# Moving z's normalisation on GpSimd, two diagonals and a sign operation in a fused Mamba and mixture-of-experts kernel

## The chip, the cores and the metric

The kernel runs on 8 cores of one Trainium2 chip, one launch. The metric is device microseconds of the slowest core. The cores do not talk to each other: core c takes 128 of the 256 tokens of batch element c // 2, and cores of the second half also work through the first 128 tokens (the history) to get the state they start from. All cores run the same program; a flag that is 0 or 1 multiplies the history's contribution.

## The reference, cut to what matters

```python
# x (4,256,256), ctx_1024 (4,256,128), z = _layernorm(x) with z[b, channel, token]
x = einsum('bld,ed->bel', ctx, in_proj_w)
x = silu(conv1d(x, 4 taps) + conv_b)                  # "u" in the kernel
dt_low, Bm, Cm = split(einsum('bdl,ed->bel', x, x_proj_w), [8, 24], axis=1)
dt = softplus(einsum('brl,dr->bdl', dt_low, dt_proj_w) + dt_proj_b)
A = -exp(A_log)                                       # (256, 16)
for t: state = state * exp(dt_t * A) + (dt_t * u_t) * B_t ; y_t = sum_n state * C_t
y = (y + D * u) * silu(z)
x = x + tanh(g_xattn) * y
# then: layernorm, router, top 8 of 32, softmax, 32 experts of 96 hidden units
x = x + tanh(g_ffn) * ffn(layernorm(x))
```

The layer norm that gives z runs over the last axis of x, 256 values; z then enters only through silu(z), which multiplies the scan's result.

## The kernel before

The work is written out by hand, one program for each engine, ordered by semaphores. Each engine works strictly in the order of its own program, and a wait holds everything behind it.

**Front part (to about 16 us).** TensorE projects the context into two halves of 128 channels (L802), VectorE and ScalarE apply the four taps (L590 to L598, L409, L411), GpSimd adds one partial sum (L321) and clears a buffer (memset, L323). ScalarE's tanh (L416) and VectorE's `gate_input` (L604) make u: one instruction for half 0, and two for half 1 (the first 128 tokens, then the last 128), each with two SBUF inputs, th and ch. GpSimd then builds the first step's diagonal matrix of A (L326) and the diagonals of D (L330), each by a product with the identity. TensorE multiplies u by the combined matrix to give dt's argument (L826, semaphore `v_ready`). VectorE takes statistics of x for z (`z_statistics`, bn_stats, L610, two instructions), clears the sign bit of the argument (L620, the sign operation), and ScalarE makes exp and log of it. VectorE's `softplus` (L629 to L638) finishes dt, once for the history and once for the own tokens. GpSimd splits a small matrix in four instructions meanwhile (L335 to L341).

**Start of the loop (16 to 19.5 us).** VectorE makes duT for the history (L673), GpSimd du for the own tokens (L355). VectorE's `drive(s)` (L646) multiplies du by B's rows; `drive(0)` waits for du. ScalarE makes the first step's decays in two halves (L480), and VectorE multiplies each half by duT (L680, inputs diagA and duT, both in SBUF, semaphore `ED_first`). TensorE's `states(0)` (L903) needs `drive(0)` and, for each half, its `ED_first`; it adds the state that the history leaves. VectorE finishes z's statistics with two bn_aggr (L686) and an addition of eps (L688, semaphore `z_var`).

**The loop, eight steps of two states.** ScalarE: own decays (L474), the history's exponentials `hist_decay(s)` (L468), exponentials of the diagonals (L427). GpSimd: `leave(s)` for s = 1 to 7 multiplies the history's decay matrices by duT (L346, semaphore `ED_ready`), and `add_pair` adds products (L350). TensorE: `states(s)` (L903), which waits for `drive(s)` and `leave(s)`, then `exponents(s+2)` (L886), `rows(s+2)` (L867) and `add_products` (L915). VectorE: `scan(s)` (L657), `product(s)` (L665), `drive(s+2)` (L646); `scan(s)` waits for `states(s)`. Between `leave(1)` and `leave(2)` GpSimd raises z's variance to the power of -1/2 (L363) and normalises z in two instructions (L366, `zn_ready`). zn is first read by ScalarE near the loop's end (L496).

**After the loop.** The scan's result is multiplied by silu(z), x is added, normalised and routed, and eight chunks of four experts follow. Their fp32 weights are split into a high part by ScalarE (L511) and low parts by GpSimd (L379, L386) and VectorE (L703, L709).

TensorE also runs matmuls of zeros that nothing reads (`keep_awake`, L793).

Of the kernel before, what the change touches and what calls it, by code (L numbers as in the profile page):

```python
# [11 lines left out]
ALU = mybir.AluOpType  # L12
# [6 lines left out]
T = B * L // CORES  # L19
DM = 128  # L20
H = 2
# [8 lines left out]
EPS = 1e-5  # L30
# [38 lines left out]
def build(nc, first, later, dt_w, sel, a_diag, xz, xr, w_gu, w_dn, out):  # L69
    with ExitStack() as stack:  # L70
        def sb(name, shape, dt=F32):
            return stack.enter_context(nc.sbuf_tensor(name, shape, dt))

        def sem(name):
            return stack.enter_context(nc.semaphore(name))
# [5 lines left out]
        xzs = sb("xzs", [P, H, L])  # L81
# [5 lines left out]
        minus_half = sb("minus_half", [P, H])  # L87
# [9 lines left out]
        st1 = sb("st1", [P, H, 6])  # L97
        mv1 = sb("mv1", [P, H, 2])
        rs1 = sb("rs1", [P, H])
        zn = sb("zn", [P, H, T])  # L100
# [71 lines left out]
        def c2(name, a=0, n=None):  # L172
            lo, hi = LATER[name]
            return pk2[:, lo + a:(hi if n is None else lo + a + n)]
# [51 lines left out]
        def down_low_made(c):  # L226
# [8 lines left out]
        zeros_set, ones_set, pow_set, e_zero, dA_zero = (  # L235
            sem("zeros_set"), sem("ones_set"), sem("pow_set"), sem("e_zero"), sem("dA_zero"))
# [6 lines left out]
        th_done, u_ready = sem("th_done"), sem("u_ready")  # L243
        z_stats, z_mean, z_var, z_rstd = sem("z_stats"), sem("z_mean"), sem("z_var"), sem("z_rstd")
        zn_ready, ez_done, ez_log, z_sigmoid, sz_ready, szT_psum, szT_ready = (
            sem("zn_ready"), sem("ez_done"), sem("ez_log"), sem("z_sigmoid"), sem("sz_ready"),
            sem("szT_psum"), sem("szT_ready"))
# [63 lines left out]
        @block.gpsimd  # L311
        def _(pool):
            nc.gpsimd.memset(zeros[:, :], 0.0).then_inc(zeros_set, 1)  # L313
            nc.gpsimd.memset(minus_half[:, :], -0.5).then_inc(pow_set, 1)
            nc.gpsimd.memset(eps[:, :], EPS).then_inc(eps_set, 1)
            nc.gpsimd.memset(ev[:, :, DI:].rearrange("p g o -> p (g o)"), 0.0).then_inc(e_zero, 1)
            nc.gpsimd.memset(dA[:, :, :, 0:1].rearrange("p n h o -> p (n h) o"), 0.0).then_inc(dA_zero, 1)

            pool.wait_ge(tap0_done, 1)
            pool.wait_ge(tap1_done, 1)  # L320
            nc.gpsimd.tensor_tensor(ch[:, 1, :], ch[:, 1, :], th[:, 1, :], ALU.add).then_inc(tap01_done, 1)  # L321

            nc.gpsimd.memset(Bz[:, :, :].rearrange("p n t -> p (n t)"), 0.0).then_inc(Bz_zero, 1)  # L323
            pool.wait_ge(later_in, 16)
            pool.wait_ge(A_ready, 1)
            nc.gpsimd.tensor_tensor(  # L326
                diagA[:, 0, :, :, :], ident.unsqueeze(1).unsqueeze(1).to_broadcast([P, H, PAIR, P]),
                Aneg[:, :].rearrange("p (h n) -> p h n", h=H)[:, :, 0:PAIR].unsqueeze(3).to_broadcast([P, H, PAIR, P]),
                ALU.mult).then_inc(diag_first, 1)
            nc.gpsimd.tensor_tensor(diagD[:, :, :], ident.unsqueeze(1).to_broadcast([P, H, P]),  # L330
                                    c2("D").unsqueeze(2).to_broadcast([P, H, P]), ALU.mult).then_inc(diagD_ready, 1)

            pool.wait_ge(bc_kept, 1)
            pool.wait_ge(bc_high, 1)
            nc.gpsimd.tensor_tensor(bcr[:, :], bcf[:, :], bc[:, :], ALU.subtract).then_inc(bc_split, 1)  # L335
            pool.wait_ge(bc_split, 1)
            nc.gpsimd.tensor_copy(bc[0:64, :], bcr[0:64, :]).then_inc(bc_split, 1)
            pool.wait_ge(bc_split, 2)
            nc.gpsimd.tensor_tensor(bcr[0:32, :], bcr[0:32, :], bc[0:32, :], ALU.subtract).then_inc(bc_split, 1)
            pool.wait_ge(bc_split, 3)  # L340
            nc.gpsimd.tensor_copy(bc[0:32, :], bcr[0:32, :]).then_inc(bc_split, 1)  # L341

            def leave(s):

                pool.wait_ge(ET_ready, s)
                nc.gpsimd.tensor_tensor(ET[:, s, :, :, :], ET[:, s, :, :, :], duT_pairs, ALU.mult).then_inc(ED_ready, 1)  # L346

            def add_pair(s):
                pool.wait_ge(prod_done, s + 1)
                nc.gpsimd.tensor_tensor(X[:, PAIR * s, :, :], X[:, PAIR * s, :, :], X[:, PAIR * s + 1, :, :],  # L350
                                        ALU.add).then_inc(paired, 1)

            pool.wait_ge(dt_ready, 2)
            pool.wait_ge(u_ready, H + 1)
            nc.gpsimd.tensor_tensor(du[:, :, :], dt[:, 1, :].rearrange("p (h t) -> p h t", h=H), u[:, :, T:L],  # L355
                                    ALU.mult).then_inc(du_ready, 1)
            pool.wait_ge(duT_ready, 1)
            for s in range(1, STEPS):
                leave(s)
                if s == 1:  # L360
                    pool.wait_ge(pow_set, 1)
                    pool.wait_ge(z_var, 1)
                    nc.gpsimd.tensor_tensor(rs1[:, :], mv1[:, :, 1], minus_half[:, :], ALU.pow).then_inc(z_rstd, 1)  # L363
                    pool.wait_ge(z_rstd, 1)
                    for h in range(H):
                        nc.gpsimd.tensor_scalar(zn[:, h, :], xzs[:, h, 0:T], mv1[:, h, 0:1], rs1[:, h:h + 1],  # L366
                                                ALU.subtract, ALU.mult).then_inc(zn_ready, 1)
                if 3 <= s < PAIRED + 2:
                    add_pair(s - 3)
            add_pair(PAIRED - 1)  # L370
            pool.wait_ge(z_sigmoid, 1)
            pool.wait_ge(zn_ready, H)
            nc.gpsimd.tensor_tensor(sz[:, :, :], zn[:, :, :], ez[:, :, :], ALU.mult).then_inc(sz_ready, 1)

            def split_low(c, w):

                pool.wait_ge(high_done, 2 * c + 1 + w)
                hi, lo = slot(c)[:, 0, w, :, :], slot(c)[:, 1, w, :, :]
                nc.gpsimd.tensor_tensor(lo.rearrange("p k c -> p (k c)"),  # L379
                                        wgu[:, c, w, :, :].rearrange("p k c -> p (k c)"),  # L380
                                        hi.rearrange("p k c -> p (k c)"),
                                        ALU.subtract).then_inc((low_gate, low_up_pool)[w], 1)

            def split_low_down(c):
                pool.wait_ge(high_down, c + 1 - WHOLE)
                nc.gpsimd.tensor_tensor(wd_parts(c)[:, 1, :, :], wd[:, c * CM:(c + 1) * CM, :], wd_parts(c)[:, 0, :, :],  # L386
                                        ALU.subtract).then_inc(low_down_pool, 1)

            split_low(0, 0)
            split_low(0, 1)  # L390
            for c in range(1, UP_ON_DVE):
                split_low(c, 0)
                split_low(c, 1)
            for c in range(UP_ON_DVE, CHUNKS):
                split_low(c, 0)
                if c - 2 < DOWN_ON_DVE:
                    split_low_down(c - 2)
            for c in range(CHUNKS - 2, DOWN_ON_DVE):
                split_low_down(c)
# [178 lines left out]
        def _(dve):  # L578
# [28 lines left out]
            def z_statistics(h):  # L607

                dve.wait_ge(xz_in, 16)
                nc.vector.bn_stats(st1[:, h, :], xzs[:, h, :]).then_inc(z_stats, 1)  # L610
# [4 lines left out]
            gate_input(1, slice(0, T))  # L615
            gate_input(1, slice(T, L))

            z_statistics(0)
            dve.wait_ge(v_ready, 1)
            nc.vector.tensor_scalar(ev[:, 0, 0:DI].bitcast(I32), pv[:, 0, :].bitcast(I32), SIGN_OFF, None,  # L620
                                    ALU.bitwise_and).then_inc(abs_hist, 1)
            z_statistics(1)

            def softplus(g):
# [36 lines left out]
            def product(s, first=0, n=PAIR):  # L661
# [10 lines left out]
            dve.wait_ge(dt_ready, 1)  # L672
            nc.vector.scalar_tensor_tensor(duT[:, :], puT, c1("flag"), dt[:, 0, :], ALU.mult,  # L673
                                           ALU.mult).then_inc(duT_ready, 1)
            dve.wait_ge(du_ready, 1)
            drive(0)
            dve.wait_ge(duT_ready, 1)
# [3 lines left out]
                                        duT[:, h * P:(h + 1) * P].unsqueeze(1).to_broadcast([P, PAIR, P]),  # L681
                                        ALU.mult).then_inc(ED_first, 1)
            drive(1)
            for h in range(H):
                dve.wait_ge(z_stats, h + 1)
                nc.vector.bn_aggr(mv1[:, h, :], st1[:, h, :]).then_inc(z_mean, 1)  # L686
            dve.wait_ge(z_mean, H)
            nc.vector.tensor_scalar(mv1[:, :, 1], mv1[:, :, 1], EPS, None, ALU.add).then_inc(z_var, 1)  # L688
            for s in range(STEPS):
                scan(s)  # L690
                if s + 1 < STEPS:
# [399 lines left out]
```

## Time and profile before

| | us |
|---|---|
| two timed executions | 79.0 and 78.55, median 78.78 |
| the profiled execution, its own time | 78.46 |
| its span, slowest core (core 1) | 76.7 |
| spans of the other cores | 75.5 to 76.6 |
| busy on core 1: TensorE / VectorE / ScalarE / GpSimd | 69.1 / 55.9 / 53.1 / 52.1 |

The span runs from the first to the last instruction of a core; the time holds 1.76 us more around it. In the timeline each row is: start in us, length in us, engine, line, operation, output<-inputs with their shapes, how many instructions are merged, and in brackets how long the engine was idle before and what released it. A merged row's length runs from the first start to the last end. The next instruction's start may lie up to 0.1 us ahead of the end of the one before it, as they overlap.

### The profile page before, as it was taken

The page shows a single profiled execution, that of the slowest core. Times are in us where ns is not written, and L with a number is a line of the kernel's source. Part 1 is how long each engine was busy: PE and PEld are TensorE (multiplying, and loading weights), DVE is VectorE, ACT ScalarE, POOL GpSimd, SP SyncE. Part 2 cuts the span into 40 slices and gives each one's busy share as a digit, 9 for nine tenths or more (in the row PEclk, how much of TensorE's full clock was granted, in tenths as well). Part 3 has the DMA queues.
Part 4 walks back from the last instruction along what each step waited for, and adds up shares of the span by engine and source line. Part 5 has one row for each costly group of instructions (what it writes and reads, how often), then busy time and mean ns, then how long its engine had stood idle before and what let it go on. Part 6 is the DMA issues. An engine that isn't in the chain of part 4 may idle for free. (4 is left out here: it accounts for less than half of the span.)

```text
span 76.7 us, 1333 instructions; the slowest of 8 cores (75.5 to 76.7 us)
## 1 busy us (share of the span) xinstructions
PE 69.1 (90%) x442; PEld 50.4 (66%) x442; DVE 55.9 (73%) x119; ACT 53.1 (69%) x109; POOL 52.1 (68%) x51
## 2 busy tenths in 40 slices
PE   5979999999985999999989879796999999999960
PEld 2448488678673889888975255364777768677740
DVE  0168928878989499899986557559983949899640
ACT  6245807739999599889984637999997984724200
POOL 2008921730799868788899999189999999993000
PEclk9999569999999999999999999999999999999999
DMA  1698999999999999999995000000000000000001
GB/s 14 147 153 265 339 286 300 342 327 311 378 359 329 302 365 327 385 311 306 314 349 205 3 0 0 0 0 0 0 0 9 0 0 0 0 0 0 0 0 68
DMA packets 2870, 12.45 MB, mean 162 GB/s; under 512 B 424, under 2 KB 936, under 8 KB 2480
## 3 DMA queue, kind: packets, MB, share of 16 engines
q1 hardware_dynamic: 2864, 12.38, 50.8%
q8 instruction: 3, 0.05, 0.2%
q14 instruction: 3, 0.02, 0.1%
HBM read 12.25 MB, written 0.13 MB: 161 GB/s over the span
## 5 line engine op out<-in xcount | busy, mean ns | idle before, releaser
L379 POOL TENSOR_TENSOR gate_up_parts<-wgu,gate_up_parts 128x768 f16<-128x768 f32 x9 | 14.5, 1642 | 2.3 <-ACT gate_up_parts L511 2.3
L346 POOL TENSOR_TENSOR diagA<-diagA,duT 128x512 f32<-128x512 f32 x7 | 8.9, 1271 | 5.4 <-ACT diagA L468 5.4
L657 DVE TENSOR_TENSOR_SCAN X<-dA,ps 128x512 f32<-128x512 f32 x8 | 9.7, 1216 | 1.8 <-ACT dA L474 1.1
L793 PE MATMUL ps<-zeros 128*128 128x512 bf16 x32 | 10.1, 450 | 0.9 <-POOL zeros L313 0.9
L474 ACT ACTIVATE dA<-dt,Aneg 128x127 f32<-128x127 f32 x32 | 10.1, 390 | 0.0
L903 PE MATMUL ps<-Bz,diagA 128*128 128x128 f32 x64 | 8.8, 280 | 1.1 <-POOL diagA L346 0.9
L763 DVE SCALAR_TENSOR_TENSOR hh<-ps,we,sg 128x96 f32<-128x96 f32 x32 | 7.9, 306 | 2.1 <-ACT sg L554 1.8
L903 PEld LDWEIGHTS ps<-Bz,diagA 128*128 128x128 f32 x64 | 7.8, 191 | 1.8 <-issue 1.4
L886 PE MATMUL ps<-diagA,tail 128*128 128x256 f32 x32 | 8.4, 391 | 0.5 <-ACT diagA L427 0.4
L386 POOL TENSOR_TENSOR dA<-wd,dA 128x768 f16<-128x768 f32 x3 | 7.1, 2365 | 0.0
L982 PE MATMUL ps<-gate_up_parts,xhi 128*128 128x384 f16 x20 | 6.5, 325 | 0.5 <-DVE xhi L729 0.5
L560 ACT ACTIVATE hT<-ps 128x384 f16<-128x384 f32 (+1 forms) x8 | 3.9, 493 | 4.1 <-PE ps L997 4.1
L886 PEld LDWEIGHTS ps<-diagA,tail 128*128 128x128 f32 x32 | 5.5, 190 | 1.8 <-ACT diagA L427 1.0
L983 PE MATMUL ps<-gate_up_parts,xhi 128*128 128x384 f16 x20 | 6.5, 326 | 0.0
L793 PEld LDWEIGHTS ps<-zeros 128*128 128x128 bf16 x32 | 3.2, 111 | 4.4 <-issue 1.5
L915 PE MATMUL ps<-pk,X 128*128 128x128 f32 x40 | 5.9, 281 | 0.2 <-DVE X L665 0.2
L511 ACT ACTIVATE gate_up_parts<-wgu 128x1536 f16<-128x1536 f32 x4 | 5.9, 1474 | 0.0
L646 DVE TENSOR_TENSOR ps<-du,ps 128x512 f32<-128x512 f32 x8 | 5.5, 690 | 0.4 <-POOL du L355 0.4
L665 DVE TENSOR_TENSOR X<-X,ps 128x512 f32<-128x512 f32 (+1 forms) x9 | 5.6, 626 | 0.3
L774 DVE TENSOR_TENSOR hT<-ps,hT 128x384 f16<-128x384 f32 x6 | 3.3, 552 | 3.1 <-ACT hT L560 3.1
L915 PEld LDWEIGHTS ps<-pk,X 128*128 128x128 f32 x40 | 5.0, 191 | 0.4 <-DVE X L665 0.4
L554 ACT ACTIVATE sg<-ps 128x384 f32<-128x384 f32 x8 | 3.9, 492 | 1.8 <-PE ps L988 1.2
(158 smaller groups left out, 159.2 us busy)
## 6 DMA issues: line engine op xcount, KB each, us to landing
wgu<-w_gu SPq DMA_DIRECT2D x8, 768.0 KB, 21.0
wd<-w_dn SPq DMA_DIRECT2D x2, 1536.0 KB, 23.3
diagA<-a_diag SPq DMA_DIRECT2D x1, 1024.0 KB, 9.6
diagA<-a_diag SPq DMA_DIRECT2D x1, 512.0 KB, 7.1
pk<-later SPq DMA_DIRECT2D x1, 257.0 KB, 5.3
xzs<-xz SPq DMA_DIRECT2D x1, 256.0 KB, 4.0
diagA<-a_diag SPq DMA_DIRECT2D x1, 256.0 KB, 5.6
pk<-first SPq DMA_DIRECT2D x1, 216.0 KB, 2.5
```

What stands on the lines that cost most here:

```text
L346: nc.gpsimd.tensor_tensor(ET[:, s, :, :, :], ET[:, s, :, :, :], duT_pairs, ALU.mult).then_inc(ED_ready, 1)
L379: nc.gpsimd.tensor_tensor(lo.rearrange("p k c -> p (k c)"), wgu[:, c, w, :, :].rearrange("p k c -> p (k c)"), hi.rearrange("p k c -> p (k ...
L386: nc.gpsimd.tensor_tensor(wd_parts(c)[:, 1, :, :], wd[:, c * CM:(c + 1) * CM, :], wd_parts(c)[:, 0, :, :], ALU.subtract).then_inc(low_down ...
L474: ins = nc.scalar.activation(dA[:, n, h, 1:], dt[:, 1, h * T + 1:(h + 1) * T], ACT.Exp, scale=Aneg[:, h * NS + n:h * NS + n + 1])
L657: nc.vector.tensor_tensor_scan(X[:, n, :, :].rearrange("p k h t -> p (k h t)"), dA[:, n, :, :].rearrange("p k h t -> p (k h t)"), drive_at ...
L763: ins = nc.vector.scalar_tensor_tensor(hh[:, c % 2, units], U(c)[:, units], we[:, n:n + 1], sg[:, c % 2, units], ALU.mult, ALU.mult)
L793: mm(ps[:, bank, :], zeros[:, :].to_broadcast([P, P]), zeros[:, :].to_broadcast([P, 512]), start=True, stop=True, skip_group_check=True)
L886: ins = mm(bank, tail[:, h, :], diagA[:, s, h, :, :].rearrange("p k d -> p (k d)"), start=True, stop=True)
L903: ins = mm(drive_at(s)[:, at:at + T], ET[:, s, h, k, :], Bz[:, PAIR * s + k, :], start=False, stop=True, skip_group_check=True)
L915: ins = mm(Y[:, h * P:(h + 1) * P], X[:, PAIR * s + k, h, :], ident[:, :], start=False, stop=True, skip_group_check=True)
L982: mm(bank, xhi[:, k, :], part[:, 0, w, k, :], start=(k == 0), stop=False)
L983: mm(bank, xhi[:, k, :], part[:, 1, w, k, :], start=False, stop=False)
```

## The change

Three edits. First, on GpSimd the power and the two normalisations of z move from between `leave(1)` and `leave(2)` to the place behind du and ahead of `leave(1)`; with them VectorE's two bn_aggr and the addition of eps move from behind `drive(1)` to behind duT, ahead of `drive(0)`. Second, GpSimd waits for all of u before it builds the diagonals. Third, VectorE's sign operation comes ahead of both statistics instead of between them.

```diff
             pool.wait_ge(later_in, 16)
             pool.wait_ge(A_ready, 1)
+            pool.wait_ge(u_ready, H + 1)
             nc.gpsimd.tensor_tensor(
                 diagA[:, 0, :, :, :], ...
                                     ALU.mult).then_inc(du_ready, 1)
+            pool.wait_ge(pow_set, 1)
+            pool.wait_ge(z_var, 1)
+            nc.gpsimd.tensor_tensor(rs1[:, :], mv1[:, :, 1], minus_half[:, :], ALU.pow).then_inc(z_rstd, 1)
+            pool.wait_ge(z_rstd, 1)
+            for h in range(H):
+                nc.gpsimd.tensor_scalar(zn[:, h, :], xzs[:, h, 0:T], mv1[:, h, 0:1], rs1[:, h:h + 1],
+                                        ALU.subtract, ALU.mult).then_inc(zn_ready, 1)
             pool.wait_ge(duT_ready, 1)
             for s in range(1, STEPS):
                 leave(s)
-                if s == 1:
-                    (the same lines)
...
-            z_statistics(0)
             dve.wait_ge(v_ready, 1)
             nc.vector.tensor_scalar(ev[:, 0, 0:DI].bitcast(I32), pv[:, 0, :].bitcast(I32), SIGN_OFF, None,
                                     ALU.bitwise_and).then_inc(abs_hist, 1)
+            z_statistics(0)
             z_statistics(1)
...
                                            ALU.mult).then_inc(duT_ready, 1)
+            for h in range(H):
+                dve.wait_ge(z_stats, h + 1)
+                nc.vector.bn_aggr(mv1[:, h, :], st1[:, h, :]).then_inc(z_mean, 1)
+            dve.wait_ge(z_mean, H)
+            nc.vector.tensor_scalar(mv1[:, :, 1], mv1[:, :, 1], EPS, None, ALU.add).then_inc(z_var, 1)
             dve.wait_ge(du_ready, 1)
             drive(0)
...
             drive(1)
...
             for s in range(STEPS):
```

## Rows read from the trace of the kernel before

**Rows 1.** The cores: span and mean granted TensorE clock.
```profile
core 1: 76.7 us, clock 0.978
core 4: 76.0 us, clock 1.000
```

**Rows 2.** The page, part 2: core 1's granted clock in 40 slices, tenths.
```profile
PEclk9999569999999999999999999999999999999999
```

**Rows 3.** Timeline of core 1, the front part, 8 to 13 us.
```profile
8.41 1.04 POOL L326 TENSOR_TENSOR diagA<-pk,Aneg 128x512 f32<-128x512 f32 x1
...
9.70 1.60 PE L826 MATMUL ps<-WcT,u 128*128 128x256 f32 x4
...
11.34 0.42 DVE L620 TENSOR_SCALAR ev<-ps 128x256 int32<-128x256 int32 x1 [1.41 <-PE ps L826]
11.69 0.42 DVE L610 BATCH_NORM_STATS2 st<-xzs 128x6 f32<-128x256 f32 x1
...
12.25 0.29 DVE L629 TENSOR_SCALAR wv<-ev 128x256 f32<-128x256 f32 x1 [0.15 <-ACT ev L439]
```

**Rows 4.** By source line (ns min/median/max), and timeline, VectorE beside GpSimd.
```profile
L604 DVE SCALAR_TENSOR_TENSOR u<-th,ch x3: 293/415/1162, 7.7 to 8.4; 128x128 f32<-128x128 f32 x2, 128x256 f32<-128x256 f32 x1
...
14.71 0.28 POOL L341 CAST bc<-bcr 32x128 bf16<-32x128 f32 x1
14.74 0.54 DVE L634 SCALAR_TENSOR_TENSOR rest<-wv,rest 128x256 f32<-128x256 f32 x1
...
L709 DVE TENSOR_TENSOR X<-wd,X x2: 1026/1666/2305, 65.9 to 69.5; 128x768 f16<-128x768 f32 x2
```

**Rows 5.** Timeline of core 1, start of the loop, 15.7 to 19.5 us.
```profile
15.79 0.48 DVE L673 SCALAR_TENSOR_TENSOR duT<-ps,pk,dt 128x256 f32<-128x256 f32 x1
...
15.96 0.72 POOL L355 TENSOR_TENSOR du<-dt,u 128x256 f32<-128x256 f32 x1 [0.96 <-DVE dt L638]
...
17.62 0.79 DVE L680 TENSOR_TENSOR diagA<-diagA,duT 128x256 f32<-128x256 f32 x2 [0.20 <-ACT diagA L480]
...
18.23 1.09 PE L903 MATMUL ps<-Bz,diagA 128*128 128x128 f32 x8
...
18.92 0.24 DVE L686 BATCH_NORM_AGGREGATE mv<-st 128x2 f32<-128x6 f32 x2
...
19.45 1.22 DVE L657 TENSOR_TENSOR_SCAN X<-dA,ps 128x512 f32<-128x512 f32 x1
```

**Rows 6.** Timeline of core 1, GpSimd from its first history product on.
```profile
19.73 1.26 POOL L346 TENSOR_TENSOR diagA<-diagA,duT 128x512 f32<-128x512 f32 x1 [3.05 <-ACT diagA L468]
20.96 0.72 POOL L363 TENSOR_TENSOR rs<-mv,minus_half 128x2 f32<-128x2 f32 x1
21.78 1.58 POOL L366 TENSOR_SCALAR zn<-xzs,mv,rs 128x128 f32<-128x128 f32 x2
23.33 2.49 POOL L346 TENSOR_TENSOR diagA<-diagA,duT 128x512 f32<-128x512 f32 x2
```

**Rows 7.** Timeline of core 1, the early steps of the loop, other engines.
```profile
20.16 1.13 PE L886 MATMUL ps<-diagA,tail 128*128 128x256 f32 x4 [0.17 <-ACT diagA L427]
...
21.33 0.60 ACT L468 ACTIVATE diagA<-ps 128x512 f32<-128x512 f32 x1
...
23.46 0.39 PE L867 MATMUL ps<-bc,selT 96*128 96x128 bf16 x4
...
24.74 1.13 PE L903 MATMUL ps<-Bz,diagA 128*128 128x128 f32 x8 [0.89 <-POOL diagA L346]
...
25.98 1.22 DVE L657 TENSOR_TENSOR_SCAN X<-dA,ps 128x512 f32<-128x512 f32 x1 [1.05 <-ACT dA L474]
...
26.77 0.60 ACT L468 ACTIVATE diagA<-ps 128x512 f32<-128x512 f32 x1 [0.83 <-PE ps L886]
```

**Rows 8.** Timeline of core 1, VectorE in the later steps.
```profile
31.21 1.22 DVE L657 TENSOR_TENSOR_SCAN X<-dA,ps 128x512 f32<-128x512 f32 x1 [0.24 <-issue]
...
37.97 1.21 DVE L657 TENSOR_TENSOR_SCAN X<-dA,ps 128x512 f32<-128x512 f32 x1
```

More of the change, by code:

```diff
@@ L359, in _ @@
                 leave(s)
-                if s == 1:
[L361 to L367, printed above, removed]
                 if 3 <= s < PAIRED + 2:
@@ L683, in _ @@
             drive(1)
[L684 to L688, printed above, removed]
             for s in range(STEPS):
```

## The prediction

> **What bounds the kernel now.** I read the cores first: the slowest spans 76.7 us and an undisturbed one 76.0 us [rows 1]. Then the page's clock line: on core 1 the granted clock falls from full (2.4 GHz) to about half (1.2 GHz) in two of the 40 slices, roughly 7.7 to 11.5 us [rows 2]. Then that core's timeline of this stretch: the matmuls that make dt's argument take 1.60 us and end at 11.30, and only then can VectorE do the sign operation at 11.34, although it had been free for 1.41 us [rows 3]. So on the core that sets the time TensorE bounds the front part, not VectorE.
>
> The third view is the eight steps of the scan (19.4 to 40 us). In the second half VectorE runs back to back: the scan at 31.21 to that at 37.97 is 6.76 us, which is two full turns of 2.46 and a scan with its product, 1.85 [rows 8]. The holes lie in the early steps: TensorE waits 0.89 us for GpSimd, VectorE 1.05 us (the view names ScalarE's dA, but the matmuls of states(2) at 24.74 ended just before, at 25.87), and ScalarE 0.83 us for TensorE [rows 7]. GpSimd is late there because z's power and normalisation stand between its first and second product: the first ends at 20.99, the second starts only at 23.33 [rows 6]. What comes after the loop hangs on its end by dependencies, and the weight transfers end well before they are used, so a gain at the end of the loop is a gain of the kernel.
>
> **Part 1, z moved ahead of the history's products.** On GpSimd 2.34 us (20.99 to 23.33) leave the place between products 1 and 2 [rows 6]. The second product then waits for ScalarE's exponential of step 2, which ends at 21.93 (21.33 + 0.60) [rows 7]; with 0.1 us of reaction it starts at 22.05 and ends at 23.3. TensorE's states(2) stands behind the rows' matmuls of 23.46. Back-to-back groups overlap a little (states(0) ends by the view at 19.32 with the next already running), so I take 23.7 as its earliest start, 1.04 before 24.74. The scan follows 1.24 later, as in 24.74 to 25.98: 24.95 instead of 25.98 [rows 7]. **A clean move would be worth 1.0 us**, since VectorE is back to back from there (but for the 0.24 us that the view calls issue [rows 8], which I keep).
>
> Does the new place cost nothing? On VectorE the three small z instructions fill 18.92 to 19.45, 0.53 us [rows 5]. Behind duT (ends 16.27) they run from 16.18 to about 16.62, and drive(0), queued behind them, waits for du, ready at 16.68, anyway [rows 5]: nothing, at most 0.1 us. They leave a place where scan(0) has to wait for states(0) (19.32) in any case, so nothing is gained there either. On GpSimd du ends at 16.68; the power needs z_var (16.62 plus some 0.09, as du started 0.09 after dt) and starts at 16.71; 0.82 later, as in 20.96 to 21.78 [rows 6], the first normalisation starts at 17.53. Two of 0.80 each end at 19.1, and product 1 starts at 19.73 only [rows 6]. By GpSimd's own queue the move is free, with 0.6 us to spare.
>
> **But it is not free for VectorE.** The page's source view shows VectorE's u operation at 293 ns and once at 1,162 ns for the same 128x128 shape; the long one ended at 9.59, 0.14 after GpSimd's diagonal (8.41 + 1.04 = 9.45) [rows 3, 4]. At 14.74 a VectorE operation with two SBUF inputs starts 0.03 after a GpSimd cast, and ends 0.29 after the cast's end at 14.99; at 65.9 us and later the same split takes 2.31 us behind a GpSimd operation and 1.03 alone [rows 4]. So a VectorE instruction with two SBUF inputs stands still until a GpSimd instruction that was ahead of it has ended. In the new order the first normalisation (17.53) is 0.09 us ahead of the products on the first diagonals, L680, at 17.62 [rows 5]; these have two SBUF inputs (diagA, duT) and today run with GpSimd idle. I work this out, with the pair served in the order of asking: the first half of L680 waits until 18.33 and ends at 18.62 (0.29 after, as above); the second normalisation asked at 18.31, runs behind it, to about 19.33; the second half of L680 ends at 19.6 instead of 18.41. I assume this order of asking because at 8.4 us GpSimd's diagonal, ahead by 0.02, got in between two of VectorE's u operations.
>
> The Trainium skill (SBUF — State Buffer, "SBUF: two separate sides") says that VectorE and GpSimd share one port pair as an exclusive lock: a VectorE instruction with two SBUF inputs and a GpSimd instruction that reads SBUF shut each other out for a whole instruction. The trace agrees (1,162 ns against 293). Going by GpSimd's queue alone the move is worth 1.0 us; by this rule it is worth what the next paragraph gives.
>
> What follows from 19.6: the second half of states(0) starts 0.18 later (as 18.05 to 18.23 today [rows 5]), at 19.78 instead of 18.69, and ends at 20.41; scan(0) at 20.54, 1.09 late. The exponents of step 2 could start at 19.83 today but wait for ScalarE until 20.16 [rows 7]; they now start at 20.92, 0.76 late, and ScalarE's exponential with them, at 22.09. GpSimd's product 2 ends at 22.69 + 0.1 + 1.25 = 24.04, so states(2) hangs on TensorE's queue: 23.7 + 0.76 = 24.45, and scan(2) at 25.69: **0.29 us earlier than today's 25.98**. VectorE's chain alone (20.54 + two turns of 2.46 = 25.46) allows it. ScalarE: two turns from 21.33 to 25.94 (26.77 less 0.83) [rows 7] are 4.61, from 22.09 that gives 26.70, 0.07 early, so it keeps up as well. Bounds of this part: 1.05 gained if nothing blocks; 0.1 lost if the blocked stretch grows by another 0.4 us.
>
> **Part 2, the diagonals behind u.** The added wait holds GpSimd until u's last piece; u takes 0.29 instead of 1.16, so it ends near 8.72, and the diagonals run 8.8 to 10.5 instead of 8.4 to 10.1. Nothing stands behind them on GpSimd until 13.2 and their first reader is at 16.4. VectorE gains up to 0.87 us. On core 1 this buys nothing, as the sign operation waits for TensorE until 11.30 [rows 3]; on an undisturbed core it buys a part of 0.87, but such a core is already 0.7 us below the slowest [rows 1]. Bounds: 0 to 0.87, I take 0, by the rows of core 1.
>
> **Part 3, the sign operation ahead of both statistics.** On core 1 the first statistics (0.34 of queue time) leave a wait of 1.41 us and come between the sign operation and softplus. Today one fits between sign (11.34) and softplus (12.25), with 0.15 idle [rows 3]; two need 0.32 + 0.34 + 0.34 = 1.03 against 0.91: **0.12 us lost**, all of it ahead of dt. Bounds 0 to 0.34.
>
> **The sum.** 0.29 - 0.12 = 0.17 us gained. The profiled execution took 78.46 us (span 76.7, 1.76 around it), the two timed ones 79.0 and 78.55, median 78.78. On the profiled one the sum is 78.29, on the median 78.61; with three executions known I take a point between, **78.45 us**. The likeliest case's own range is 78.1 to 78.9.
>
> **Rivals.** *A, the port costs the path little.* The two halves of L680 run as a pair behind one normalisation (end 18.95, inside TensorE's slack of 0.33 before 20.16), or the power is slow enough to put the normalisations behind both. For: a margin of 0.09 us is thin. Against: every overlap in rows 4. Gain 1.0 - 0.12: 77.7 us. *B, VectorE's first half wins the port.* Then only the second waits for one normalisation, until about 19.05; exponents(2) are late by 0.17 and the loop gains about 0.85, net 0.73: 77.9 us. *C, slower: TensorE's clock falls inside the loop.* The blocked L680 leaves TensorE with only half of states(0) between 18.4 and 19.8. If the clock falls for two slices, as at 7.7 to 11.5 us [rows 2], fp32 matmuls there run at half speed while TensorE is near the bound of each step; the front part shows a price of 0.7 us at least (76.7 against 76.0) and two slices at half speed could cost 1.9. With 1.2 that is 79.6 us. It decides once TensorE's idle stretch matters to the clock; against it, 0.89 us of idle at 23.85 left the clock at full [rows 2, 7]. *D, nothing changes* (the early holes are filled by something else): 78.75 us.
>
> **How the numbers follow.** Forecast 0.48, A 0.18, B 0.18, C 0.10, D 0.06. The range 77.6 to 79.3 takes A, B and D in and leaves most of C out. Two per cent is 1.6 us, about what a measurement of this kernel tells from no change; only executions without any low-clock core in front would pass it below (0.05), only the worst of C above (0.03): faster 0.05, same 0.92, slower 0.03.
>
> **What would show it.** Right: GpSimd's normalisations at about 17.5 to 19.3 on core 1's scale, one of the two L680 instructions or both well above 0.43 us, scan(0) about 1 us later behind duT than today, products 1 and 2 of GpSimd no longer apart by 2.34 us, scan(2) only some 0.3 us earlier, u's last piece at 0.29 us. Wrong: L680 at 0.43 twice (then A), or TensorE's clock below full between 18 and 40 us (then C).

## The result and the profile after

The changed kernel takes **77.17 us** (median of 11 runs) against 78.19 us (10 runs) of the kernel before: ratio 0.987, 95% interval 0.983 to 0.991. That is 1.0 us less, within the 2% that a measurement of this kernel is asked to tell. The forecast was 78.45 us with a range from 77.6 to 79.3: the change was forecast to be within 2% and is, but the time lies 0.43 below the range. The profiled execution took 78.24 us.

The cores view of that execution; two cores ran at a lower clock [rows 1 are its counterpart].

```profile
core 0: 73.9 us, clock 1.000
core 1: 76.4 us, clock 0.977
...
core 3: 74.4 us, clock 1.000
...
core 7: 76.5 us, clock 0.977
```

Such a core has two slices of the page's clock line below full, as in [rows 2]:

```profile
PEclk9999659999999999999999999999999999999999
```

Most executions have none: in 13 of the changed kernel 7 of 104 cores ran at below 0.99, in 23 of the kernel before 10 of 184. So I compare two cores at full clock that begin the front part at the same time: core 6 of before (L604 at 8.03) and core 3 of after (8.01). Timeline of core 6 of before, VectorE:

```profile
8.03 0.41 DVE L604 SCALAR_TENSOR_TENSOR u<-th,ch 128x256 f32<-128x256 f32 x1
8.59 1.37 DVE L604 SCALAR_TENSOR_TENSOR u<-th,ch 128x128 f32<-128x128 f32 x2 [0.15 <-ACT th L416]
...
10.22 0.40 DVE L620 TENSOR_SCALAR ev<-ps 128x256 int32<-128x256 int32 x1
...
18.05 0.17 DVE L688 TENSOR_SCALAR mv<-mv 128x2 f32<-128x2 f32 x1
...
18.31 1.22 DVE L657 TENSOR_TENSOR_SCAN X<-dA,ps 128x512 f32<-128x512 f32 x1
...
24.84 1.22 DVE L657 TENSOR_TENSOR_SCAN X<-dA,ps 128x512 f32<-128x512 f32 x1 [1.06 <-ACT dA L474]
...
72.92 0.48 DVE L783 SCALAR_TENSOR_TENSOR ob<-ps,tg,x 128x256 f32<-128x256 f32 x1 [0.89 <-PE ps L1014]
```

Timeline of core 3 of after, VectorE and GpSimd:

```profile
8.01 1.06 DVE L604 SCALAR_TENSOR_TENSOR u<-th,ch 128x256 f32<-128x256 f32 x3
...
9.24 1.04 POOL L327 TENSOR_TENSOR diagA<-pk,Aneg 128x512 f32<-128x512 f32 x1 [0.44 <-DVE u L604]
...
9.71 0.43 DVE L619 TENSOR_SCALAR ev<-ps 128x256 int32<-128x256 int32 x1 [0.64 <-PE ps L826]
...
14.42 0.73 POOL L356 TENSOR_TENSOR du<-dt,u 128x256 f32<-128x256 f32 x1 [0.96 <-DVE dt L638]
...
14.92 0.25 DVE L679 TENSOR_SCALAR mv<-mv 128x2 f32<-128x2 f32 x1
...
15.32 0.73 POOL L360 TENSOR_TENSOR rs<-mv,minus_half 128x2 f32<-128x2 f32 x1 [0.17 <-DVE mv L679]
...
16.08 0.79 DVE L685 TENSOR_TENSOR diagA<-diagA,duT 128x256 f32<-128x256 f32 x2 [0.20 <-ACT diagA L480]
...
16.15 2.09 POOL L363 TENSOR_SCALAR zn<-xzs,mv,rs 128x128 f32<-128x128 f32 x2
...
17.91 1.22 DVE L657 TENSOR_TENSOR_SCAN X<-dA,ps 128x512 f32<-128x512 f32 x1 [0.44 <-PE ps L903]
18.21 1.26 POOL L347 TENSOR_TENSOR diagA<-diagA,duT 128x512 f32<-128x512 f32 x1
...
20.46 1.27 POOL L347 TENSOR_TENSOR diagA<-diagA,duT 128x512 f32<-128x512 f32 x1 [0.99 <-ACT diagA L468]
...
23.36 1.22 DVE L657 TENSOR_TENSOR_SCAN X<-dA,ps 128x512 f32<-128x512 f32 x1
...
28.90 1.22 DVE L657 TENSOR_TENSOR_SCAN X<-dA,ps 128x512 f32<-128x512 f32 x1 [0.54 <-ACT dA L474]
...
71.74 0.48 DVE L783 SCALAR_TENSOR_TENSOR ob<-ps,tg,x 128x256 f32<-128x256 f32 x1 [0.89 <-PE ps L1014]
```

Read the two side by side. From the first L604 to L783, the last VectorE instruction, it was 64.89 us and is 63.73: **1.16 us less**. I call this distance u to ob; for the cores of one kernel that run alike (here cores 0, 2 and 3) it repeats within 0.05 and mostly within 0.02, so it sees what the runs' spread hides. Where the 1.16 come from:

- Front part: u takes 1.06 instead of 1.93 (8.03 to 9.96). The sign operation gains only 0.49 (2.19 before, 1.70 now behind L604), as it now waits for TensorE. At scan(0) 0.38 are left.
- Start of the loop: GpSimd's normalisation (16.15) began 0.07 *behind* L685 (16.08), which kept its 0.79. It was GpSimd that stood still: the first normalisation took 1.30 instead of 0.80, with no loss to the path.
- scan(2) comes 15.35 behind L604 instead of 16.81: 1.46 less, 1.08 of it from the loop.
- scan(4) gives 0.30 back, with 0.54 of idle time ahead of it. Nothing changes from there on; from x2's statistics (L719) to ob every kernel takes 32.22 to 32.25.

The two normalisations of core 3 apart:

```profile
16.15 1.30 POOL L363 TENSOR_SCALAR zn<-xzs,mv,rs 128x128 f32<-128x128 f32 x1
```
```profile
17.45 0.79 POOL L363 TENSOR_SCALAR zn<-xzs,mv,rs 128x128 f32<-128x128 f32 x1
```

Where the first matmuls took longer, the sign operation waits longer for TensorE. The first two lines are TensorE of core 4, the third TensorE of core 3, the last two VectorE of core 4:

```profile
3.53 2.10 PE L802 MATMUL ps<-pk 128*128 128x259 f32 x4
5.42 1.06 PE L793 MATMUL ps<-zeros 128*128 128x512 bf16 x2
```
```profile
4.99 0.60 PE L793 MATMUL ps<-zeros 128*128 128x512 bf16 x2
```

```profile
8.49 0.41 DVE L604 SCALAR_TENSOR_TENSOR u<-th,ch 128x256 f32<-128x256 f32 x1
...
10.65 0.43 DVE L619 TENSOR_SCALAR ev<-ps 128x256 int32<-128x256 int32 x1 [1.09 <-PE ps L826]
```

Those matmuls end 2.01 ahead of L604 on core 4 and 2.42 on core 3, though the view shows the clock as full on both; why isn't shown. The sign operation is 2.16 behind L604, about as before (2.19): that core keeps little but the loop's gain (u to ob 64.18). Such cores are among a run's slowest, so a run as a whole gains less than 1.16.

### The profile page after: what moved, and what is told of

The parts are those of the page before. It is cut to its first block and busy times, and to the rows that moved or that the text cites. A ratio compares the mean times of both kernels' runs of the same rounds, so it can differ in the third digit from the quotient of the medians.

```text
span 76.5 us, 1333 instructions; the slowest of 8 cores (73.9 to 76.5 us)
## 1 busy us (share of the span) xinstructions
PE 69.5 (91%) x442; PEld 50.5 (66%) x442; DVE 55.0 (72%) x119; ACT 53.0 (69%) x109; POOL 52.7 (69%) x51
## 5 line engine op out<-in xcount | busy, mean ns | idle before, releaser
L886 PE MATMUL ps<-diagA,tail 128*128 128x256 f32 x32 | 8.5, 395 | 0.6 <-ACT diagA L427 0.4
L886 PEld LDWEIGHTS ps<-diagA,tail 128*128 128x128 f32 x32 | 5.5, 189 | 2.1 <-ACT diagA L427 1.2
```

Source lines behind the costliest of these rows:

```text
L886: ins = mm(bank, tail[:, h, :], diagA[:, s, h, :, :].rearrange("p k d -> p (k d)"), start=True, stop=True)
```

## The experiments

The intervals below are of the ratio to the kernel before. "One" marks a single execution with a profile. "u to ob" is for the cores at full clock whose first matmuls were in time.

| kernel | ratio, 95% interval | us | u to ob |
|---|---|---|---|
| before | 1 | 77.8 to 78.6 | 64.89 |
| change | 0.987 [0.983, 0.991] | 77.17 | 63.73 |
| z's part alone | 0.988 [0.984, 0.991] | 77.10 | 64.13 |
| wait for u alone | 0.996 [0.992, 1.001] | 78.24 | 64.51 |
| sign alone | 0.998 [0.994, 1.002] | 77.94 | 64.79 |
| change without sign | 0.990 [0.986, 0.994] | 77.23 | 63.75 |
| normalisations surely ahead | one | 78.24 | 64.16 |
| normalisations in gaps | 0.983 [0.977, 0.989] | 77.10 | 63.75 |
| diagonals of step 2 early | 0.977 [0.971, 0.983] | 76.79 | 63.36 |
| three zeros fewer ahead of u | 0.997 [0.993, 1.001] | 78.06 | 63.73 |
| D's diagonals beside L685 | one | 77.45 | 64.16 |
| diagonals of 2 and 3 early | 0.986 [0.978, 0.993] | 77.16 | 63.26 |
| and history's decays first | 0.984 [0.974, 0.994] | 77.46 | 63.36 |
| change again | 0.995 [0.991, 0.999] | 77.97 | 63.73 |
| diagonals ahead of u | one | 78.96 | 64.7 to 65.6 |
| diagonals beside u's last piece | one | 76.88 | 63.73 |

The same change stands in it twice, with 0.987 and 0.995. So ratios of two kernels that differ by less than 0.01 are not told apart here, and I go by u to ob. None of the ratios shows a change beyond 2%: four intervals, that of "diagonals of step 2 early" among them, reach from below 0.98 to above it.

Two theories to begin with. *Theory 1*: the port costs L685 nothing, since the normalisation comes behind it; the gain is z's part, capped later by another chain. *Rival*: the port did cost what I had worked out, and what was gained comes from u or the sign operation.

**Each part alone.** The change without the other two edits:

```diff
-            pool.wait_ge(u_ready, H + 1)      # in front of the diagonals
...
+            z_statistics(0)                   # back ahead of the sign operation
             dve.wait_ge(v_ready, 1)
```

> Only z's power, normalisation and VectorE's three small instructions are moved; no wait for u, the sign operation stays between the statistics. Theory 1 (loop and front are separate gains, and the port costs the path nothing): the two halves of the first diagonals' product on VectorE take 0.43 us each, GpSimd's second history product starts about 2.25 us after the first, and the loop's end comes 0.8 us earlier behind duT than before: ratio 0.990. Rival (the whole gain is the front part's): ratio 1.00. Forecast's own step (the port): one of the two halves takes over 0.8 us and the gain is about 0.3 us, ratio 0.996.

u to ob was 64.11 to 64.16 on all eight cores, about 0.76 less than before, with scan(0) where it was (10.28 behind L604), scan(2) 1.08 earlier and scan(4) 0.77 earlier. So z's part is worth 0.76, and nothing is blocked.

```diff
             pool.wait_ge(A_ready, 1)
+            pool.wait_ge(u_ready, H + 1)
```

> Only GpSimd's wait for u ahead of the diagonals. Theory 1: u's last piece takes 0.29 instead of 1.16 us; on a core at full clock the statistics then end before the matmuls of the argument do, so the sign operation waits for those: about 0.5 us earlier, and nothing is lost behind it. Ratio 0.994. Rival (the front is bound by TensorE on the slowest core, as the forecast had it): ratio 1.000.

On five cores 64.51, 0.38 less, all of it there at scan(0). On two others 64.69 and 64.92, where TensorE's matmuls came later than u asked for them, and 65.88 on one at low clock: the same edit gives 0.38, 0.2 or nothing, by the core (expected was 0.5).

```diff
-            z_statistics(0)
             dve.wait_ge(v_ready, 1)
             (the sign operation)
+            z_statistics(0)
```

> Only the sign operation ahead of both statistics, with GpSimd's diagonals still beside u. Theory 1: on a core at full clock the sign operation comes 0.34 us earlier and softplus starts 0.11 us later behind it: a gain of 0.2 us, ratio 0.997. Rival: a loss of 0.12 us as on a core whose matmuls are late, ratio 1.0015.

64.79 to 64.81 on four cores (0.10 less), 64.95 and 65.08 on two others (up to 0.19 more), 66.08 and 68.33 on two at low clock. On the four VectorE, not TensorE, was late: the sign operation gained 0.34 (1.86 behind L604 instead of 2.20). At duT 0.24 of it was left, as two statistics now stand between sign and softplus, and at scan(0) 0.10: TensorE's exponents (L886), which L680 hangs on by way of ScalarE, began 7.23 behind L604 instead of 7.25. The expected gain of 0.2 left this out.

The change with `z_statistics(0)` back ahead of the sign operation:

> The change without its third edit: z moved and the wait for u, the sign operation stays between the statistics. Theory 1: once u is short, the first statistics fit into VectorE's wait for the matmuls, and the third edit only puts two statistics between sign and softplus: 0.1 us better than the change, ratio 0.985 against the change's 0.987. Rival (all three edits add up): 0.2 to 0.3 us worse than the change, ratio 0.990.

63.75 where TensorE was in time: behind the wait for u the sign edit gains 0.02, not the 0.10 that it gains alone. That is neither the 0.1 that it was to cost here nor the 0.2 to 0.3 of the rival. The rows of core 0 of this kernel tell why (u begins at 8.20, D's product is GpSimd's L331):

```profile
10.81 0.38 DVE L629 TENSOR_SCALAR wv<-ev 128x256 f32<-128x256 f32 x1
```
```profile
10.43 0.61 POOL L331 TENSOR_TENSOR diagD<-pk 128x256 f32<-128x256 f32 x1
```

L629 ends at 11.19, 0.15 behind the product's end (11.04) and 2.99 behind L604. On core 3 of the change it begins later and takes 0.29, but ends at 11.00, again 0.15 behind the product (10.85) and 2.99 behind L604. So it is on every core of the two kernels whose matmuls were in time (0.149 to 0.152): GpSimd's product sets that end in both. On cores that wait for TensorE the edit costs 0.05: from sign to ob 61.95 to 61.99 without it, 62.00 to 62.03 with it.

**Is the normalisation harmless because it is late, or always?** VectorE's three small instructions were put right behind the statistics, so that the power and the normalisation start as du ends.

```diff
             z_statistics(1)
+            (bn_aggr twice, addition of eps)
...
-            (the same lines, behind duT)
```

> The change, with VectorE's three small z instructions moved up behind the two statistics, so that z_var is there long before du and GpSimd's power starts right at du's end. The first normalisation then starts about 0.13 us ahead of the product on the first diagonals. Forecast's step (the port is given in the order of asking, one instruction each): VectorE's first half of L680 takes about 1.0 us, then the second normalisation, then the second half, ended 1.2 us late; scan(0) 1.09 us late behind duT. Rival 1 (VectorE, once it waits, gets the port next and keeps it for both halves): only the first half is long (0.9 to 1.1 us), the second 0.43, and scan(0) is 0.65 to 0.7 us late. Rival 2 (a normalisation with one SBUF input blocks nothing): both halves 0.43 us, scan(0) on time. The front part itself is some 0.3 to 0.5 us later, as the three instructions stand ahead of softplus.

Timeline of this kernel, core 1, first GpSimd, then VectorE with the two halves of L685 apart:

```profile
15.26 0.73 POOL L360 TENSOR_TENSOR rs<-mv,minus_half 128x2 f32<-128x2 f32 x1
16.09 0.80 POOL L363 TENSOR_SCALAR zn<-xzs,mv,rs 128x128 f32<-128x128 f32 x1
```
```profile
16.24 0.57 DVE L685 TENSOR_TENSOR diagA<-diagA,duT 128x256 f32<-128x256 f32 x1 [0.21 <-ACT diagA L480]
```
```profile
16.73 0.41 DVE L685 TENSOR_TENSOR diagA<-diagA,duT 128x256 f32<-128x256 f32 x1
...
18.22 1.22 DVE L662 TENSOR_TENSOR_SCAN X<-dA,ps 128x512 f32<-128x512 f32 x1 [0.47 <-PE ps L903]
```

The normalisation is now 0.15 ahead of L685, with 0.65 of it still to run. The first half of L685 takes 0.57, 0.15 more than in the change, and ends at 16.81, 0.08 *before* the normalisation does (16.89). The rule of the prediction would end it 0.29 behind, at 17.18. The second half takes 0.41. Six cores look like this, and there scan(0) is 0.15 late behind duT. On cores 0 and 2 the order is the same, 0.14 apart, and GpSimd is the one that waits:

```profile
15.97 1.07 POOL L363 TENSOR_SCALAR zn<-xzs,mv,rs 128x128 f32<-128x128 f32 x1
```
```profile
16.11 0.42 DVE L685 TENSOR_TENSOR diagA<-diagA,duT 128x256 f32<-128x256 f32 x1 [0.20 <-ACT diagA L480]
```

There scan(0) is on time. The prediction asked for 1.09 us late at scan(0); it was 0 to 0.15, and at scan(1) it had gone. None of the three expectations fits both halves; rival 2 is the nearest. So it was not the order alone: **GpSimd's normalisation holds VectorE's product for a small part of its length, not to its end**. The two engines do shut each other out, as the 1.07 here and the 1.30 in the change show on GpSimd's side. (u to ob is 64.16 because the three small instructions now lie in the front part, where VectorE is late.)

```diff
             for s in range(1, STEPS):
                 leave(s)
+                (z's normalisation s - 1, for s = 1 and 2)
```

> The change, but only the power stays ahead of the first history product; one normalisation goes behind the first product and one behind the second, where GpSimd is idle for 0.99 and 1.07 us in the changed kernel. Theory (the gain of the z move is only that 2.3 us of work left one gap of 1 us): each normalisation of 0.8 us fits in its gap, the history's products start where they do in the change, and the time is the change's, ratio 0.987 +- 0.003. Rival (any GpSimd work between the history's products costs): ratio 0.990 or more.

63.75, the change's own to 0.02. The normalisations no longer stand anywhere near L685, and nothing is gained: in the change they cost the path nothing.

**What does hold the port?** Two kernels put a GpSimd product with two inputs against VectorE. In the first D's diagonals were built 0.28 ahead of L685:

```diff
+            (diagD's product, behind z's power)
             for h in range(H):
                 nc.gpsimd.tensor_scalar(zn[:, h, :], ...
```

> The kernel of the normalisation-first experiment with one more thing between the power and the normalisations: GpSimd's product for the diagonals of D (two SBUF inputs, 0.61 us), so that it, and not a normalisation, is some 0.1 to 0.2 us ahead of VectorE's L685. Theory (GpSimd holds the port only while data move: nearly all of a product with two inputs, about 0.15 us of a normalisation): the first half of L685 now waits for the product's end and takes 0.55 to 0.8 us instead of 0.42. Rival (whoever VectorE's first half meets, it is not held by more than 0.15 us): at most 0.5 us.

The halves took 0.62 and 0.41, and scan(0) came 3.85 us behind duT against 3.65 in the change. GpSimd and VectorE, core 1, again with the halves apart:

```profile
15.88 0.62 POOL L359 TENSOR_TENSOR diagD<-pk 128x256 f32<-128x256 f32 x1
16.48 2.01 POOL L363 TENSOR_SCALAR zn<-xzs,mv,rs 128x128 f32<-128x128 f32 x2
```
```profile
16.16 0.62 DVE L685 TENSOR_TENSOR diagA<-diagA,duT 128x256 f32<-128x256 f32 x1 [0.20 <-ACT diagA L480]
```
```profile
16.70 0.41 DVE L685 TENSOR_TENSOR diagA<-diagA,duT 128x256 f32<-128x256 f32 x1
```

The product ended at 16.50 and the first half at 16.78, 0.28 behind it, on all eight cores alike. That is what the prediction's rule gives (0.29 behind, as in [rows 4]). The price was only 0.20, because the product had only 0.33 left to run when VectorE asked. The first expectation (0.55 to 0.8 for the first half) holds, and the rival's limit of 0.5 is broken. So it is GpSimd's normalisation that is different, not L685. By the same 0.28, the normalisation of the kernel above let VectorE go at about 16.53, some 0.44 after its start; this is an estimate, and no run tells whether its operation, its two scalars read from memory or its small size makes the difference. Here too the normalisation, 0.23 ahead of the second half, had to wait for it and took 1.23.

In the second, made from the kernel before, the 1.8 us memset went behind the diagonals, so that they start ahead of u's pieces:

```diff
-            nc.gpsimd.memset(Bz ...)
...
             (diagA's product, diagD's product)
+            nc.gpsimd.memset(Bz ...)
```

> The kernel before, with GpSimd's clearing of the buffer (1.8 us) moved behind the two diagonal products, so that these run as soon as their inputs are there, up to 1.8 us earlier, and are well ahead of some piece of u or of the last taps. Theory 1 (GpSimd, once ahead, holds the port to its end): the piece of u that starts during a product ends 0.14 to 0.3 us after the product's end, so one piece takes 0.6 us or more. Theory 2 (only an instruction that gets in at the moment between two of VectorE's keeps the port long; one that is ahead by some tenths has largely finished its transfer): no piece is more than 0.2 us longer than 0.29 or 0.41.

Core 4, GpSimd and VectorE, and the view by source line of VectorE's u:

```profile
7.91 1.04 POOL L325 TENSOR_TENSOR diagA<-pk,Aneg 128x512 f32<-128x512 f32 x1 [1.28 <-DMA pk<-later]
8.91 0.66 POOL L329 TENSOR_TENSOR diagD<-pk 128x256 f32<-128x256 f32 x1
9.51 1.80 POOL L331 MEMSET Bz<- 128x2048 f32 x1
```
```profile
8.15 1.57 DVE L604 SCALAR_TENSOR_TENSOR u<-th,ch 128x128 f32<-128x128 f32 x2 [0.15 <-ACT th L416]
...
10.86 0.60 DVE L629 TENSOR_SCALAR wv<-ev 128x256 f32<-128x256 f32 x1
```
```profile
L604 DVE SCALAR_TENSOR_TENSOR u<-th,ch x3: 414/696/949, 7.6 to 9.0; 128x128 f32<-128x128 f32 x2, 128x256 f32<-128x256 f32 x1
```

The two pieces of 0.29 took 0.95 and 0.70. The first asked 0.24 behind the product and ended at 9.10, 0.15 after the product's end (8.95). The next product, queued behind, got in between the pieces, and the second ended at 9.72, 0.15 after its end (9.57). The other cores agree: every piece of 128 columns that met a product ended 0.15 behind its end, and every first piece of 256 columns 0.28. Here too the prediction's rule holds to the letter. Whether GpSimd's next instruction gets in between two of VectorE's is not settled: this product did, while the normalisation of the change and the one behind D's product ran only after both halves of L685.

The last of them lets GpSimd's diagonals start one piece of u early:

```diff
-            pool.wait_ge(u_ready, H + 1)
+            pool.wait_ge(u_ready, 2)
```

> The change, with GpSimd's wait lowered to u's second piece, so that the diagonal product comes 0.1 to 0.2 us behind the start of u's last piece. Both theories: the last piece holds the port, takes 0.29 us, and the product starts or runs later by up to 0.2 us. If the last piece takes over 0.6 us, then VectorE being ahead doesn't protect it, and the order of asking plays no part.

The last piece kept its 0.29, as GpSimd needed 0.24 to start, and u to ob is 63.73 as with the full wait.

**What caps z's part?** In the change step 2's diagonals of A stand on ScalarE behind `hist_decay(1)`; here they go ahead of it.

```diff
             diagonals(1)
+            diagonals(2)
...
             hist_decay(1)
-            diagonals(2)
```

> The change, with ScalarE's exponential of the diagonals of step 2 moved ahead of the loop, into its wait of 1.13 us for dt. Theory (in the changed kernel the early steps hang on the chain ScalarE, TensorE, ScalarE, so 0.5 us taken from ScalarE there shows): the exponents of step 2 start 0.33 us earlier and so does everything behind them; scan(4) on VectorE, idle for 0.54 us in the change, comes 0.3 us earlier; ratio 0.983. Rival (VectorE or GpSimd bounds the loop once z is out of it): ratio 0.987 as the change.

The scans of core 3, from the timeline:

```profile
17.98 1.22 DVE L657 TENSOR_TENSOR_SCAN X<-dA,ps 128x512 f32<-128x512 f32 x1 [0.44 <-PE ps L903]
...
23.37 1.21 DVE L657 TENSOR_TENSOR_SCAN X<-dA,ps 128x512 f32<-128x512 f32 x1
...
28.59 1.22 DVE L657 TENSOR_TENSOR_SCAN X<-dA,ps 128x512 f32<-128x512 f32 x1 [0.23 <-issue]
```

scan(4) stands 10.61 behind scan(0), in the change 10.99 (28.90 less 17.91), before 11.77. The 0.54 idle ahead of scan(4) is 0.23, and u to ob is 0.37 shorter. So what took 0.30 of z's gain back was the chain of ScalarE's exponentials and TensorE's exponents in the early steps, and it can be moved. The ratio is 0.977 [0.971, 0.983], an interval that just touches that of the change.

> The change with ScalarE's exponentials of the diagonals of steps 2 and 3 both ahead of the loop. Theory (with step 2's there, TensorE's own chain over the first history product bounds the early steps, no longer ScalarE): nothing beyond what step 2 alone gave, ratio 0.977 +- 0.004, u to result 63.3 to 63.4 us on cores at full clock. Rival (ScalarE's amount of work bounds on): another 0.3 to 0.5 us, ratio 0.972.

With step 3's diagonals moved too, u to ob is 63.26, 0.10 less again and close to the 63.3 to 63.4 of the theory. The timing shows no more than the change (0.986), because five of its six runs had a core at low clock; the one without took 76.31 us.

> Diagonals of steps 2 and 3 early, the normalisations in GpSimd's gaps, and on ScalarE the history's exponential of step 1 ahead of the own decays of step 0. Theory (leave(1) is the next thing that is late: it waits for this exponential): leave(1) starts 1.1 us earlier, states(1) 0.38 earlier, scan(0) 0.2 later as its decays come later, scan(1) 0.25 earlier, the loop's end 0.3 us earlier than with the diagonals alone: ratio 0.973. Rival (scan(0)'s delay is passed on through VectorE, which is back to back from scan(1) on): ratio 0.979 or more.

This had the normalisations in GpSimd's gaps, both diagonals early, and `hist_decay(1)` ahead of the own decays. scan(0) came 0.8 late, since step 0's own decays now stood behind `hist_decay(1)`, which itself waited 0.48 for TensorE: they began 1.08 later than in the kernel before this one. u to ob is 63.36, 0.10 more than there. The rival held.

**Does the low-clock core matter?** The three matmuls of zeros ahead of u's first matmuls (0.8 us of TensorE), which nothing reads, are left out:

```diff
-FILL_START, FILL_CHANNELS, FILL_PROJ, ... = 6, 2, 3, ...
+FILL_START, FILL_CHANNELS, FILL_PROJ, ... = 6, 2, 0, ...
```

> The change, without the three matmuls of zeros that TensorE runs between the bias and the opening of the drive banks (they compute nothing that is read). Theory (after the change TensorE bounds the front on cores whose first matmuls were late or run at the low clock): on these cores the sign operation comes up to 0.6 us (full clock) or 1.3 us (low clock) earlier, on the others nothing changes at all as u is waited for: 0.2 us in the slowest core, ratio 0.985. Rival (the zeros keep the clock up): more cores show the low clock, and the median is 1 us worse or more, ratio 1.00.

In the profiled execution its five full-clock cores stand at 63.73 to 63.77, and none at 63.94 to 64.18 as three of the change's do; its three low-clock cores stand at 64.94 to 65.02 instead of 65.62 and 65.72. That fits with matmuls of zeros that delay late cores, by 0.7 instead of the expected 1.3, but single executions don't show it. But 70 of 96 cores ran at low clock, against 12 of 136 of the kernel before measured beside it, and the time is 78.06 us. With one more measurement of the change itself:

> The changed kernel once more, on the chip of these runs, to set the others beside it: ratio 0.987, u to result 63.7 us on cores at full clock whose first matmuls were in time.

77.97 against 77.94 us, 0.995, at the same u to ob of 63.73. A low-clock core was in 8 of its 12 runs against 6 of 17 of the kernel before; its four runs without one took 77.05 to 77.22 us, those of before 77.82 on average. The cores' gain is the same; how much of it the median shows depends on how many runs catch such a core. Nothing shows that the change itself makes them more frequent: 7 of 104 cores and 8 of 96 here, together 7.5%, against 10 of 184, 12 of 136 and 10 of 136 before, together 7.0%.

## Why the prediction missed

**What was right.** The second product of GpSimd waits for ScalarE as said, and a clean move was to be worth 1.0 at scan(2): it measured 1.08. VectorE's small instructions and GpSimd's queue were free in their new place. u shrank to 1.06 for its three pieces. TensorE's clock did not fall inside the loop (case C), nor did the early holes fill up (D). In its price case A is what happened, at chance 0.18: L685 lost nothing. In its order it is neither form of A: the first normalisation started behind the first half of L685, as in B, but ahead of the second, and then GpSimd waited and not VectorE.

**The step that failed: the block of L680 (L685 now), 0.71 of a gain of 1.0.** It had two links. The first was a margin of 0.09 us by which the normalisation would be ahead. It came 0.07 behind: the addition of eps ended at 15.17, not at 0.08 less, because it took 0.25 where it took 0.17 before; du's product on GpSimd, which ran beside it, ended at 15.15. The power then began 0.14 behind that end, where 0.09 had been reckoned. The second link was the price: that the normalisation would hold VectorE for its full 0.80. With the order forced, it held it for 0.15 at most. The evidence of [rows 4] was of products and a cast, and I took it over to an instruction of another kind. For a product ahead of the same L685 the rule held. The Trainium skill (SBUF — State Buffer, "SBUF: two separate sides") says that, where VectorE's instruction has two SBUF inputs and GpSimd's reads SBUF, the first to start has the shared pair for the whole instruction. The diagonals ahead of u agree (0.95 and 0.70 for a piece of 0.29, each ending 0.15 after GpSimd's product), as do D's product ahead of L685 (0.62 for 0.43, ending 0.28 after it) and the 1,162 ns of [rows 4]; the normalisation ahead of L685 does not (0.57 at most for 0.43, ending 0.08 before it), and there the measurement decides.

**The base: which core sets the time.** I let core 1 of one execution stand for the kernel [rows 1, 2] and so set u's gain to 0. But 15 of 23 runs of before and 8 of 13 of the change have no low-clock core, and the slowest span of those fell from 76.14 to 75.21 us on average. On a full-clock core the wait for u gives 0.38, and where the first matmuls were late, 0. The sign edit goes with it: 0.12 lost by the rows of core 1 (the three terms given for it, 0.32, 0.34 and 0.34, add up to 1.00 and not 1.03, so to 0.09), 0.02 gained at full clock, 0.05 lost on a core that waits for TensorE.

**The cap that I kept as a constant.** I took the 0.24 us of "issue" in front of scan(4) [rows 8] for a stall of fixed length. It was the tail of a wait: in the kernel before, in the change and with step 2's diagonals early scan(4) starts 1.58 us behind the start of its `states(4)`. With scan(2) 1.08 earlier it grew to 0.54, and the clean gain fell from 1.08 to 0.77. This erred towards too fast, so it hid a part of the error of the other two.

**The sum.** Predicted 0.29 + 0 - 0.12 = 0.17. Measured at full clock 0.76 + 0.38 + 0.02 = 1.16; on the slowest core of runs without a low clock 0.93; in the medians 1.02 (78.19 less 77.17). Of the miss of 1.28 us (78.45 less 77.17), 0.85 lies in the gain (1.02 less 0.17) and 0.43 in the base: the forecast stands on 78.62, between the profiled execution and the median of two (78.78), and ten executions have a median of 78.19. The profiled execution had two low-clock cores; whether the two timed ones had any can't be told, as only the profiled one lists its cores.

**The range.** It held case A (77.7), but at a base of 78.6; at 78.19 the same case is 77.3, outside. A range around a gain has to take in the error of the base as well.

## What to carry to other kernels

A lock between two engines is priced by the instruction that holds it: take the price only from rows of the same kind, and read from them which of the two engines waited. Where the order hangs on 0.1 us, work the case out both ways and let the range hold both. Choose the core to argue from by several executions or by the undisturbed cores, since a part worth 0.4 us on one core was worth nothing on another of the same run. When a stall is removed, ask which chain was just behind it, and read a short "issue" gap ahead of a wait as a possible end of that chain: here it took 0.30 back, and moving one exponential returned 0.37.

## What the runs showed of the hardware

- VectorE instructions with one SBUF input also lose time beside GpSimd: L629 took 0.60 us instead of 0.29 beside GpSimd's memset (9.51 to 11.31, L629 ended at 11.46, 0.15 after), and the addition of eps on 128x2 took 0.25 instead of 0.17 and ended just behind du's product.
- Behind a GpSimd product or cast that was ahead, a VectorE instruction with two SBUF inputs ended 0.15 us after it with 128 columns (L604) and 0.28 with 256 (L604, L634, L685), on every core looked at. Behind a normalisation, L685 ended 0.08 before it.
- In the change the first normalisation took 1.30 us and the second 0.79. The first had started 0.07 behind L685's first half and ended 0.59 behind its second on all eight cores: there VectorE held GpSimd.
- With three matmuls of zeros fewer in the front part 70 of 96 cores ran at low clock, instead of 7 of 104 and 8 of 96 with them.
